# One more slot for turned blocks in the first sweep, at the place of a tile that is written later

### What does this kernel compute?

```python
x = layernorm(x + L0(x, adj))      # h = adj @ (adj.T @ e); layernorm(h) * gamma + beta + x
x = layernorm(x + L1(x, adj))      # 1 - 0.1 x - 0.01 * rowsum(x * (adj @ x))
x = layernorm(x + L2(x, adj))      # relu([x, (adj @ x + x) / deg] @ W + b), divided by its norm
x = layernorm(x + L3(x, adj))      # T1 = adj @ x, T2 = 2 adj @ T1 - x, T3 = 2 adj @ T2 - T1
                                   # x @ w0 + T1 @ w1 + T2 @ w2 + T3 @ w3 + bias
```

### What was edited?

The memory of `base` gets a second name, `early_blk`, of one block's size; it begins where `base` begins. The allocation of loads has it as a seventeenth slot for blocks whose last use comes before the first write of `base`. Its first load waits for the last product that reads `e`.

```diff
-    SLOTS = 16
+    SLOTS, BASE_SLOT = 16, 16
...
         vectors = sb("vectors", [P, NT, 2, F])
+        with nc.sbuf_tensor("early_blk", [P, TB, BLK], F32) as early_blk:
+            pass
         base = sb("base", [P, NT, F])
...
-        raw_loaded = [sem(f"raw_loaded{k}") for k in range(SLOTS)]
+        raw_loaded = [sem(f"raw_loaded{k}") for k in range(SLOTS + 1)]
...
-        last_use = [0] * SLOTS
+        last_use = [0] * (SLOTS + 1)
+        last_use[BASE_SLOT] = -BLOCKS
+        first_base = min(b for b, events in after.items() for what, s, r in events if what == "base")
...
-            slot = min(range(SLOTS), key=lambda n: last_use[n])
+            slot = min(range(SLOTS + (its[-1] < first_base)), key=lambda n: last_use[n])
...
         def raw(slot):
-            return blk[:, slot]
+            return early_blk[:, :, :] if slot == BASE_SLOT else blk[:, slot]
...
                 if b >= 0:
                     sp.wait_ge(block_done, b + 1)
+                elif slot == BASE_SLOT:
+                    sp.wait_ge(u_added, BLOCKS)
                 elif slot < RING:
```

### What did one profiled run look like?

The page is one execution under the profiler, slowest core; times in us unless marked ns, Lnnn a source line. Parts: engine busy times, 40 slices in busy tenths (PEclk is TensorE's granted clock), DMA queues, the critical chain, the costliest instruction groups (busy, mean ns, idle before and its releaser), DMA issues.

```text
span 1520.5 us, 17596 instructions
## 1 busy us (share of the span) xinstructions
PE 1495.6 (98%) x6638; PEld 696.7 (46%) x6638; DVE 611.4 (40%) x1335; ACT 251.7 (17%) x492; POOL 61.4 (4%) x66
## 2 busy tenths in 40 slices
PE   8999999999999999999999999999999999999998
PEld 6555455555454533324444344443444444444332
DVE  4755555555555577423331544234111021110432
ACT  3334333434343410000100001000000000000000
POOL 0000000000000012100000110010000000000010
PEclk9999999999999999999999999999999999999999
DMA  9899999999999989999888588786388869988996
GB/s 309 323 394 410 413 409 412 412 409 412 411 406 412 350 343 386 420 422 399 295 315 292 186 330 302 290 294 247 141 328 317 300 227 348 335 318 297 364 423 258
DMA packets 122483, 519.11 MB, mean 341 GB/s; under 512 B 21116, under 2 KB 21156, under 8 KB 72356
## 3 DMA queue, kind: packets, MB, share of 16 engines
q1 hardware_dynamic: 105312, 412.64, 72.5%
q10 hardware_dynamic: 17092, 105.38, 16.6%
HBM read 411.82 MB, written 106.17 MB: 341 GB/s over the span
## 4 chain that ended last, share of the span: by engine, by line
issue 99%; POOLq 0%; POOL 0%; DVE 0%
POOL power_out L427 0%; POOLq L425 0%; POOLq L427 0%; DVE rows L916 0%; POOL ident L420 0%; POOLq L422 0%; POOL ident L422 0%; POOLq L1159 0%
## 5 line engine op out<-in xcount | busy, mean ns | idle before, releaser
L742 PE MATMUL ps_u<-blk,vectors 128*128 128x512 f32 (+1 forms) x2000 | 723.6, 596 | 2.3 <-DMA blk<-a_transposed 2.3
L742 PEld LDWEIGHTS ps_u<-blk,vectors 128*128 128x128 f32 (+1 forms) x2000 | 288.9, 171 | 389.7 <-issue 383.5
L479 ACT ACTIVATE blk<-ps_turn 128x512 f32<-128x512 f32 x400 | 206.3, 603 | 330.3 <-PE ps_turn L560 325.2
L601 PE MATMUL ps_h<-blk,u_rows 128*64 128x512 f32 x720 | 164.4, 598 | 0.0
L1081 DVE TENSOR_TENSOR part<-part,ps_u 64x512 f32<-64x512 f32 (+1 forms) x45 | 30.9, 686 | 317.1 <-PE ps_u L742 316.2
L832 DVE TENSOR_REDUCE row_part<-blk 128x4 f32<-128x2048 f32 x68 | 152.4, 2279 | 0.1
L816 DVE TENSOR_TENSOR part<-part,ps_h 128x512 f32<-128x512 f32 x80 | 55.0, 688 | 187.1 <-PE ps_h L601 187.1
L560 PE MATMUL ps_turn<-ident,blk 128*128 128x128 f32 x1072 | 126.7, 277 | 2.7 <-DMA blk<-in_adj 2.7
L560 PEld LDWEIGHTS ps_turn<-ident,blk 128*128 128x128 f32 x1072 | 118.2, 142 | 23.0 <-issue 19.5
L584 PE MATMUL ps_u<-blk,e 128*64 128x512 f32 x544 | 124.6, 597 | 0.6 <-DMA blk<-in_adj 0.6
L427 POOL TENSOR_TENSOR power_out<-power_in,minus_half 128x4 f32<-128x4 f32 x60 | 60.7, 1011 | 1455.5 <-DVEq L879 1455.5
(11 more groups left out here) (112 smaller groups left out, 569.9 us busy)
## 6 DMA issues: line engine op xcount, KB each, us to landing
blk<-a_transposed SPq DMA_DIRECT2D x291, 1024.0 KB, 6.2
a_transposed<-blk ACTq DMA_DIRECT2D x100, 1024.0 KB, 9.9
blk<-in_adj SPq DMA_DIRECT2D x67, 1024.0 KB, 22.1
nat_far<-in_adj SPq DMA_DIRECT2D x32, 1024.0 KB, 22.3
rows<-in_x SPq DMA_DIRECT2D x10, 128.0 KB, 8.9
out<-rows SPq DMA_DIRECT2D x10, 128.0 KB, 3.6
blk<-in_adj SPq DMA_DIRECT2D x4, 256.0 KB, 3.5
w3x<-in_L_gnn_weight ACTq DMA_DIRECT2D x6, 16.0 KB, 9.4
```

What stands on the lines that cost most here:

```text
L479: nc.scalar.activation(blk[:, n % RING, t, :], ps_t[t][:, :], ACT.Copy)\
L601: mm = pe.matmul(ps_h[n % 2][half(t), :], u_rows[:, t, :], blk[:, n % RING, t, :], start=t < 2, stop=t >= TB - 2)
L742: mm = pe.matmul(acc, left, tiles[:, t, :], start=first, stop=last)
```

### What were the times without the change?

| what | before |
|---|---|
| time, median of 3 runs | 1521.76 us (1519.56 to 1522.22) |
| the profiled execution, its own time | 1522.34 us |
| its span | 1520.5 us |
| TensorE matmul busy | 1495.6 us, 98% |
| VectorE busy | 611.4 us, 40% |
| ScalarE busy | 251.7 us, 17% |
| moved by DMA | 519.11 MB, mean 341 GB/s |
| loads of turned blocks | 291 of 1024 KB, median 6.2 us to landing |
| mean granted TensorE clock | 0.994 |

### What was expected?

TensorE, busy 98% of the span, was taken as the bound, with DMA queues deciding its few waits. Removing 2.49 of 3.35 us of waits gave 1521.8 - 2.5 = 1519.3 us, range 1517.3 to 1521.6 in 8 of 10 cases.

### Did it help?

The kernel needs nearly the same time, 0.18% less.

The kernel with the seventeenth slot takes 1518.83 us (median of 14 runs, 1517.39 to 1521.74), the kernel before 1522.10 us (14 runs beside it). The ratio is 0.9982 with an interval of 0.9974 to 0.999, so 2.7 us are gone (0.0018 x 1522.1), 1.5 to 4.0 by the interval. The two medians themselves lie 3.27 us apart; the ratio is used here because it comes with an interval. The profiled execution took 1519.97 us, its span is 1518.1 us against 1520.5.

A forecast was written before the change was run, and what follows sets the result against it.

The forecast's parts named there:

- The DMA has a gap when the sweeps begin, and a seventh load fits in it: First sweep's start: DMA at 184 and 223 GB/s leaves about 5 us of room; blocks land about 2.49 us sooner.
- Nothing on an engine and no byte is added, and what is won reaches the end: Whole kernel: no added work or bytes, TensorE almost never idle afterwards, so the end comes 2.5 us sooner.
- The early load may push back the first rows' loads: First rows: sharing the DMA, loads may land one transfer later, losing 2.49 us, giving 1524.3 us; no separate chance given.
- A block product takes 1.94 us, and 2.49 of the 3.35 us of waits go: First sweep on TensorE: eight matmul records take 1.94 us against 2.49 per load; about 0.9 us of waits stay.

### Why was the prediction right?

The main cause of the measured outcome is a head start of one load. The DMA had a gap when the sweeps began, 184 GB/s at 555 to 560 us where it can do 421, because all slots were taken: six loads had gone out by 545.29 us, and the seventh went at 559.73. With one more slot the seventh went at 545.59, the DMA ran at 423 GB/s in the gap and moved 1.04 MB more in the 45 us from 548 us on. Then it is full for 80 us, and TensorE, which uses blocks faster than they come, runs dry one load later: its waits for loads fall from four (3.35 us) to two (1.10 us), and the stretch from the first layer's rows to the head of the next sweep from 129.13 to 126.46 us. With the slot given only until shortly before the dry end the stretch took 126.68 us; with the slot given only there it took 129.25 us. With fifteen slots it took 130.91 us. That the gain is a head start is shown by these runs. Its exact size is not: one load at 421 GB/s is 2.49 us, and 2.67, 2.45 and 1.78 us were measured for one load more or less. With the new place in use but one of the old slots left out, so sixteen again, the stretch took 128.04 us, 1.09 less than before, from a cause that is open; the time of that kernel was not shorter (ratio 1.0004, 0.9992 to 1.0017).

The predicted time was 1519.3 us with a range of 1517.3 to 1521.6; measured were 1518.83 us, and by the ratio 2.7 us less than before where 2.5 were predicted. The ratio lies just inside the 0.2% that the prediction gave a chance of 0.63; its interval, 0.9974 to 0.999, reaches over that bound. That the median came within 0.5 us of the forecast is in part luck, as single runs spread from 1517.39 to 1521.74 us.

- "The DMA has a gap when the sweeps begin, and a seventh load fits in it": right. The traces show seven loads ahead of the sweep instead of six, one block more in the 45 us with the same work on the engines, and that the advance lasts to the end of the full stretch: the last product there that waits for a load starts 123.73 us behind the stretch's start, 126.41 before.
- "Nothing on an engine and no byte is added, and what is won reaches the end": right. 291 loads as before; 843.65 us before and 843.62 after from the last wait of the stretch to the end.
- "The early load may push back the first rows' loads": this did not happen. TensorE was busy 44.43 us of the 45 in both kernels.
- "A block product takes 1.94 us, and 2.49 of the 3.35 us of waits go": the total came close, but this term was mis-sized in its parts. 1.94 us is the length of eight records after a stop. In a run the products follow each other faster: the ten products of 80 records in 17.39 us after the change are (17.39 - 1.94) / 9 = 1.72 us apart. So a product that waits for its load costs 2.49 - 1.72 = 0.77 us, of which the timeline shows 0.55 as idle time; 0.22 us are hidden in the longer records. The waits fell by 3.35 - 1.10 = 2.25 us and not by 2.49, and two stops fewer gave the rest: 2.25 + 2 x 0.22 = 2.69 us, against the 2.67 that the stretch lost in length. The other runs give nearly the same for a stop: take the shown waits off the stretch, and 125.36 us stay with two stops (the change), 125.78 with four (before), 125.81 with four (sixteen slots, one of them the new place), 126.19 with six (the slot late) and 126.58 with eight (fifteen slots), some 0.21 us per stop. The run with the slot only early keeps 125.58 with two stops shown; its ten products took 17.63 us instead of 17.39, as the last of them started some 0.24 us late, too little to show as idle time.

The Trainium skill, "TensorE: Matmul & The Clock Gate", section "Step-by-step: what each phase is for", says that the drain of one matmul overlaps the filling of the next in a stream, so an isolated one costs more. This trace agrees in kind, with 1.94 us for eight records after a stop against 1.72 us in a run. The Trainium skill's "Perfetto Trace Analysis", section "Optimization Strategy", reads the same gap repeated on an engine that should be full as something that can mean that there is not enough SBUF for the next tile. The gaps of 0.55 us do change in number with the slots here, eight, four and two with fifteen, sixteen and seventeen; but where they stand the DMA is full, and the slot that was missing was missing 100 us earlier.

### What carries over to other kernels?

Here loads took 2.49 us a block and their use 1.72, and one more buffer was worth about one transfer, once (2.67 us), because the transfers had a gap for it ahead of the stretch in which they are full. Look for such a gap, not only at the place where the engine waits: the same buffer added behind the gap gave nothing here (129.25 us against 129.13). When waits are counted from a timeline, take the spacing of operations in a run, not the length of a record, as the cost of one.

### What was not expected of the hardware?

After an idle time of 2.60 us, some 190 us behind the stretch of the change, TensorE's granted clock drops from 2.4 to 1.2 GHz for some microseconds, and how much it costs can differ between executions of the same instructions. After the change, three products (24 records) took 5.37 us at 675 us, and behind the idle time:

```profile
867.79 7.07 PE L748 MATMUL ps_h<-blk,vectors 128*64 128x512 f32 x24 [2.60 <-issue]
```

In the run that had the slot only until shortly before TensorE runs dry, the same row:

```profile
868.26 8.18 PE L749 MATMUL ps_h<-blk,vectors 128*64 128x512 f32 x24 [2.60 <-issue]
```

After the change the granted clock was 0.50 of full speed from 869 to 871 us and full again from 872; in the other run it was 0.50 from 868 to 873 and full again from 874. The mean of the 60 us around (from 854.5 and from 855 us on) was 0.97 and 0.94. In the profiled executions of the kernel before and of the other three variants the row took 7.07 us too, so the 8.18 stand alone among six; why that execution stayed longer at 1.2 GHz is not shown. The 1.11 us between the two rows are nearly all by which that run took longer from the end of the changed stretch to its own end (844.75 us against 843.62). So one profiled execution can differ by two fifths of what this change brings (1.11 of 2.67 us), at a place 190 us behind it.
